# A graph-attention layer on one core: the sort loop takes an edge's position as a maximum, builds its node-range one-hots on VectorE, and runs its node products in 64-wide TensorE tiles

## The chip, the cores and the metric

The kernel runs on one NeuronCore of a Trainium2 chip. The metric is the device time of one execution in microseconds (us); lower is better. Five engines work side by side, each through its own instruction list, and meet only at semaphores: TensorE (PE, matrix products; PEld is its loading of weights), VectorE (DVE), ScalarE (ACT), GpSimd (POOL) and SyncE (SP, which only starts transfers here).

## The reference

Four attention heads over a graph of 12,500 nodes and 200,000 edges, with a residual and a layer norm.

```
def head(w1, bb1, w2, bb2, a1, aab1, a2, aab2):
    feats = jnp.maximum(x @ w1 + bb1, 0.0) @ w2 + bb2
    x_cat = jnp.concatenate([feats[row], feats[col], elem[:, None]], axis=1)
    hid = jnp.maximum(x_cat @ a1 + aab1, 0.0)
    e1 = (hid @ a2 + aab2)[:, 0]
    e1 = jax.nn.leaky_relu(e1, negative_slope=0.2)
    w = jnp.exp(e1 - jnp.max(e1))
    pooled = jax.ops.segment_sum(w[:, None] * feats[col], row, num_segments=n)
    row_sum = jax.ops.segment_sum(w, row, num_segments=n) + 1e-10
    return pooled / row_sum[:, None]
h = jax.vmap(head)(W1, b1, W2, b2, A1, ab1, A2, ab2)
x = _layernorm(x + jnp.transpose(h, (1, 0, 2)).reshape(n, -1), axis=-1)
```

Here `x` is 12500x256, `w1` 256x256, `w2` 256x64, `a1` 129x129 per head.

## The kernel before

The kernel has four stages. A short one counts edges by node range (a "window" is a range of 125 nodes, there are W = 100 of them). The **sort loop** puts the edges in the order of their windows in DRAM and, beside that, computes for all nodes the tables that the edges will need: node features, and their products with the upper and lower halves of `a1`. The **edge loop** then runs over 1664 tiles of 128 sorted edges. A last stage divides, adds the residual and normalises.

The change is in the sort loop. It has 25 full groups (and one for the tail), written as `group(g)` once for each engine; a group is 16 quarters, q = 0 to 15, that is 4 blocks of edges (b = q // 4) with 4 quarters (j = q % 4) each. A block is 16 edges on each of 125 partitions, a quarter is CH = 4 of these columns. The order of every engine's list is written by hand: the sorting work of quarter q first, then what the table `beside` puts next to it. Engines wait for each other by counting semaphores, so an engine that stands at a wait holds up all that is behind it in its list.

Sorting, for one quarter: ScalarE's `windows` (L1052, L1057) builds the one-hot of each edge's window, 100 wide, by an absolute difference and a ReLU, one block ahead. TensorE's `prefix` (L824) multiplies it by a strictly triangular matrix, to which two rows with each window's start are added; so PSUM holds, for each edge and each of the 100 windows, the place where the next edge of that window goes. VectorE's `pick` (L1399) takes the one entry that counts, by multiplying with the one-hot and summing, one instruction for each of the 4 columns. One block later `split` (L1408 to L1414), `slots` (L1420, L1424) and `chunks` (L1434) turn places into two more one-hots, and TensorE's `place` (L835) multiplies these. Three blocks later `turn_rows` (L845, L848), ScalarE's `take_rows`, VectorE's `row_ids` (L1445, L1450) and GpSimd's scatter (L696) write the block out.

Node products of the same group, 4 windows of 125 nodes: `hidden` (L858, 8 pieces, two matmuls of 500 columns each), `feats` (L867, 8 matmuls of 500 columns), and for each of the 4 windows `q_product` (L889) and `p_product` (L878), two matmuls each. Each of these is float32, and each float32 matmul shows as two records in the trace. `w2_s`, `ad_p` and `ad_q` hold the weights of two heads side by side, half of them zeros, so that one 128-row product serves two heads:

```
def feats(g, m):
    mm = pe.matmul(psum[:, 5 + q, 0:NG], w2_s[:, m, :], h_t[:, m, :], ...)
def p_product(g, w):
    for q in range(2):
        mm = pe.matmul(psum[0:WN, 5 + q, 0:HALF], f_t[:, q, at], ad_p[:, q, :], start=True, stop=True)
```

ScalarE empties `hidden` (L1092, L1099 for `feats`, L1104 and L1105 for `q_product`); VectorE's `p_sum` (L1457) empties `p_product`, and GpSimd's `split_p` (L707 to L714) splits it into three bfloat16 parts. `hidden` stands beside q = 1 to 8, `q_product` and `p_product` beside q = 10 to 15, with the last `p_product` beside q = 1 of the next group.

Of the kernel before, what the change touches and what calls it, by code (L numbers as in the profile page):

```python
# [22 lines left out]
ALU = mybir.AluOpType  # L23
# [3 lines left out]
BF16 = mybir.dt.bfloat16  # L27
# [3 lines left out]
def gnn_layer(nc, x, src, dst, weight, W1, b1, W2, b2, A1, ab1, A2, ab2, out):  # L31
# [20 lines left out]
    CHUNK_AT = KC_MAX // 2  # L52
# [38 lines left out]
    with ctx:  # L91
# [50 lines left out]
        w2_s = carve(MC * P).rearrange("p (m n) -> p m n", m=MC)  # L142
        ad_at = used[0]
        ad_p = carve(2 * HALF).rearrange("p (q n) -> p q n", q=2)
        ad_q = carve(2 * (HALF + P)).rearrange("p (q n) -> p q n", q=2)
# [35 lines left out]
        edge_win = carve_z(EC)  # L181
# [19 lines left out]
        picked = carve_z(CH * W).rearrange("p (c w) -> p c w", c=CH)  # L201
# [80 lines left out]
        s_win_dist = sem("s_win_dist")  # L282
# [201 lines left out]
        def _(sp):  # L484
# [7 lines left out]
            sp.wait_ge(s_const, 2)  # L492
            for m in range(MC):
                h, c = m // (HID // P), m % (HID // P)
                sp.dma_start(w2_s[:, m, (h % 2) * DO:(h % 2 + 1) * DO], W2[h, c * P:(c + 1) * P, :]).then_inc(s_weights, 16)
            for h in range(H):
                for u in range(2):
                    sp.dma_start([ad_p, ad_q][u][(h % 2) * DO:(h % 2 + 1) * DO, h // 2, (h % 2) * AT:(h % 2 + 1) * AT],
                                 A1[h, u * DO:(u + 1) * DO, :]).then_inc(s_weights, 16)
# [120 lines left out]
        def _(pool):  # L620
            pool.memset(w2_s, 0.0).then_inc(s_const, 1)
            pool.memset(acc[:, ad_at:ad_at + 2 * (2 * HALF + P)], 0.0).then_inc(s_const, 1)

# [12 lines left out]
            pool.wait_ge(s_const, 13)  # L636
# [6 lines left out]
            pool.wait_ge(s_const, 15)  # L643
# [12 lines left out]
            pool.tensor_copy(ad_q[:, 0, HALF:HALF + P], ident[:, :]).then_inc(s_const, 1)  # L656
            pool.tensor_copy(ad_q[:, 1, HALF:HALF + P], ident[:, :]).then_inc(s_const, 1)
            pool.wait_ge(s_const, 17)
            pool.affine_select(out=before[:, :], in_=before[:, :], pattern=[[0, P]], compare_op=ALU.is_ge,
# [127 lines left out]
        def _(pe):  # L787
            pe.wait_ge(s_const, 20)
# [103 lines left out]
            beside = {1: [(-1, p_product, 3), (0, hidden, 0)], 2: [(0, hidden, 1)], 3: [(0, hidden, 2), (0, feats, 0)],  # L892
                      4: [(0, hidden, 3), (0, feats, 1)], 5: [(0, hidden, 4), (0, feats, 2)], 6: [(0, hidden, 5), (0, feats, 3)],
                      7: [(0, hidden, 6), (0, feats, 4)], 8: [(0, hidden, 7), (0, feats, 5)], 9: [(0, feats, 6), (0, feats, 7)],
# [4 lines left out]
            def group(g):  # L899
# [9 lines left out]
                for q in range(PER * 4):  # L909
# [8 lines left out]
                    for off, product, n in beside.get(q, []):  # L918
                        if not isinstance(g, int) or 0 <= g + off < GROUPS:
                            product(g + off, n)  # L920
# [109 lines left out]
        def _(act):  # L1030
# [13 lines left out]
            act.wait_ge(s_const, 19)  # L1044
            act.wait_ge(s_tables, 1)

            def windows(g, b, j):

                n = (g * PER + b) * 4 + j
                since(act, s_pos, n - 7)  # L1050
                for c in range(j * CH, (j + 1) * CH):
                    op = act.activation(win_oh[0:EP, b % 2, c, :], iota_win[0:EP, 0, :], ACT.Abs, scale=-1.0,  # L1052
                                        bias=edge_win[0:EP, bass.ds((g * PER + b) * CB + c, 1)])
                op.then_inc(s_win_dist, 1)
                act.wait_ge(s_win_dist, n + 1)
                own = win_oh[0:EP, b % 2, j * CH:(j + 1) * CH, :].rearrange("p c w -> p (c w)")
                act.activation(own, own, ACT.Relu, scale=-1.0, bias=ones_f[0:EP, 0:1]).then_inc(s_oh, 1)  # L1057
# [43 lines left out]
            def take_q(g, w):  # L1101
                act.wait_ge(s_q_mm, g * 4 + w + 1)
                since(act, s_qf_st[w], g * 32)
                act.activation(qf_out[w][0:WN, 0:ZW].rearrange("p (q n) -> p q n", q=2), psum[0:WN, 2:4, 0:HALF], ACT.Copy)  # L1104
                act.activation(qf_out[w][0:WN, ZW:QW].rearrange("p (q r f) -> p q r f", q=2, r=2)[:, :, :, 0:DO],  # L1105
                               psum[0:WN, 2:4, HALF:HALF + P].rearrange("p q (r f) -> p q r f", r=2), ACT.Copy).then_inc(s_q_ev, 1)
# [5 lines left out]
            def group(g):  # L1112
                for q in range(PER * 4):
# [5 lines left out]
                    if live_b(g, b, 1):  # L1119
                        windows(g, b + 1, j)  # L1120
# [9 lines left out]
            for j in range(4):  # L1130
                windows(0, 0, j)
# [603 lines left out]
```

## Time and profile before

| | |
|---|---|
| median of 3 runs | 4785.53 us (4779.01 to 4790.11) |
| the profiled execution | 4788.67 us, of which the profile's span is 4786.9 us |
| busy in the span | PE 89%, DVE 91%, ACT 80%, POOL 57% |
| from the first group's start to the second's | 157.71 to 213.88 us |
| groups 1 to 23 of the sort loop | 213.88 to 1374.22 us: 1160.34 us |
| in these: busy | PE 1085.44, DVE 1036.88, ACT 948.40, POOL 822.12 us |
| from 1441.68 us to the end (edge loop and last stage) | 3345.22 us |

A share of the whole span says little about the sort loop, which is a quarter of it; the row for groups 1 to 23 is the one to read. Busy time counts the time in which at least one instruction of the engine runs. Idle time of an engine matters only where the others wait for it.

### The profile page before, as it was taken

Reading aid. Unit: us, or ns where it says so; the run is one execution under the profiler, and the core shown is the slowest. Engines: PE = TensorE matmul, PEld = TensorE weight load, DVE = VectorE, ACT = ScalarE, POOL = GpSimd, SP = SyncE. Lnnn points to the kernel's source line nnn. Section 1 sums busy time; section 2 is a strip of 40 time slices with the busy share of each in tenths; the row PEclk is TensorE's granted clock in tenths of the full one; section 3 lists DMA queues with packets and bytes.
Section 4 is the critical chain, followed back from the end, with each engine's and each line's share of the span. In section 5 each row is a group of like instructions: output and inputs, shape, how many; then the busy total and the mean of one; then the engine's idle time right before and its main releaser. Section 6 shows DMA issues by size and latency. Waiting matters only on the chain.

```text
span 4786.9 us, 131994 instructions
## 1 busy us (share of the span) xinstructions
PE 4257.4 (89%) x24114; PEld 3013.5 (63%) x24115; DVE 4332.7 (91%) x24178; ACT 3831.7 (80%) x12983; POOL 2743.9 (57%) x2886
## 2 busy tenths in 40 slices
PE   1599999999986999999999999999999999999990
PEld 1355555555555777777777777777777777777760
DVE  8789899889896999999999999999999999999988
ACT  1588887888875888888888888888888888888884
POOL 5367777677674555555555555555555555555544
PEclk9999999999998999999999999999999999999995
DMA  2133333333336777777777777777777777777757
GB/s 86 43 81 80 82 86 78 79 88 82 76 81 191 225 225 225 226 224 225 222 225 225 224 224 225 224 225 225 224 225 225 224 225 225 225 224 222 222 163 214
DMA packets 266916, 851.80 MB, mean 178 GB/s; under 512 B 107916, under 2 KB 109584, under 8 KB 266861
## 3 DMA queue, kind: packets, MB, share of 16 engines
q0 software_dynamic: 169920, 673.54, 50.6%
q1 hardware_dynamic: 63543, 160.18, 11.1%
q10 hardware_dynamic: 33398, 17.49, 1.4%
q8 instruction: 18, 0.29, 0.0%
q14 instruction: 37, 0.30, 0.0%
HBM read 739.10 MB, written 111.90 MB: 178 GB/s over the span
## 4 chain that ended last, share of the span: by engine, by line
PE 36%; ACT 26%; issue 3%; DVE 2%; DMA 1%; ACTq 0%; POOL 0%; SPq 0%; DVEq 0%; POOLq 0%
ACT z L1165 18%; PE psum L972 15%; PE psum L976 9%; PE psum L959 8%; ACT onehot L1194 3%; ACT onehot_t L1183 3%; PE psum L985 3%; ACT onehot L1198 2%; DMA p_win<-p_table 1%; PE psum L940 1%; DVE z L1692 1%; DVE z L1685 0%; PE psum L996 0%; ACT onehot L1196 0%; DVE z L1708 0%
## 5 line engine op out<-in xcount | busy, mean ns | idle before, releaser
L755 POOL DMA_INDIRECT z<-qf_table,rec x1664 | 1602.8, 963 | 1468.9 <-PE psum L959 996.7
L1165 ACT ACTIVATE z<-z 128x64 f32<-128x64 f32 x6656 | 1651.5, 336 | 0.0
L972 PE MATMUL psum<-p_win,onehot_t 128*128 x9984 | 1407.8, 275 | 93.1 <-ACT onehot_t L1183 66.5
L972 PEld LDWEIGHTS psum<-p_win,onehot_t 128*128 128x128 bf16 x9984 | 967.0, 97 | 540.0 <-issue 214.2
L959 PE MATMUL psum<-z,onehot 128*128 128x260 f32 x3328 | 1030.3, 391 | 4.7 <-DVE acc L1620 4.0
L976 PE MATMUL psum<-z,ident 128*128 128x258 f32 x3328 | 1002.7, 383 | 0.0
L1571 DVE SCALAR_TENSOR_TENSOR z<-z,a_b 128x129 f32<-128x129 f32 x3328 | 881.6, 289 | 5.9 <-issue 5.0
L1571 DVE SCALAR_TENSOR_TENSOR z<-psum,a_b 128x129 f32<-128x129 f32 x3328 | 828.2, 286 | 0.0
L1561 DVE TENSOR_TENSOR z<-z,psum 128x258 f32<-128x258 f32 x1664 | 699.6, 420 | 105.4 <-PE psum L976 105.0
L1620 DVE TENSOR_TENSOR acc<-acc,psum 125x260 f32 x1664 | 702.0, 422 | 25.3 <-PE psum L959 2.7
L696 POOL DMA_INDIRECT sorted_rows<-z x300 | 491.6, 1639 | 326.7 <-DVE z L1450 231.4
L959 PEld LDWEIGHTS psum<-z,onehot 128*128 128x128 f32 x3328 | 576.3, 190 | 92.6 <-DVE acc L1620 18.5
L1183 ACT ACTIVATE onehot_t<-psum 128x512 bf16<-128x512 f32 x416 | 243.7, 586 | 447.9 <-PE psum L985 447.9
L1194 ACT ACTIVATE onehot<-iota_row,rec 128x125 f32<-128x125 f32 x1664 | 525.8, 389 | 19.5 <-PE psum L959 8.8
L1052 ACT ACTIVATE z<-iota_win,z 125x100 bf16<-125x100 bf16 x1600 | 470.3, 369 | 56.3 <-DMA base_rows<-z 56.3
L976 PEld LDWEIGHTS psum<-z,ident 128*128 128x128 f32 x3328 | 502.1, 190 | 20.4
L1399 DVE SCALAR_TENSOR_TENSOR z<-psum,z 125x100 f32<-125x100 f32 x1600 | 320.5, 255 | 91.8 <-PE psum L824 91.5
L858 PE MATMUL psum<-acc 128*128 128x500 f32 x800 | 390.3, 611 | 5.6 <-ACT acc L1086 5.6
L1434 DVE TENSOR_TENSOR acc<-z 125x1280 bf16<-125x1280 bf16 x400 | 381.6, 954 | 0.8 <-issue 0.8
L985 PE MATMUL psum<-ident,onehot 128*128 128x128 f32 x1664 | 261.6, 280 | 56.4 <-ACT onehot L1198 56.2
L1198 ACT ACTIVATE onehot<-onehot,ones_f 128x500 f32<-128x500 f32 x416 | 298.2, 717 | 0.0
L985 PEld LDWEIGHTS psum<-ident,onehot 128*128 128x128 f32 x1664 | 191.5, 141 | 161.2 <-ACT onehot L1198 139.6
(220 smaller groups left out, 5584.5 us busy)
## 6 DMA issues: line engine op xcount, KB each, us to landing
p_table<-acc SPq DMA_DIRECT2D x100, 338.6 KB
p_win<-p_table SPq DMA_DIRECT2D x100, 338.6 KB
z<-qf_table,rec POOLq DMA_INDIRECT x1664, 4.5
qf_table<-acc SPq DMA_DIRECT2D x75, 339.5 KB
acc<-in_x_dram SPq DMA_DIRECT2D x25, 448.0 KB
z<-in_x_dram SPq DMA_DIRECT2D x20, 560.0 KB
out_dram<-z ACTq DMA_DIRECT2D x20, 560.0 KB
qf_table<-z SPq DMA_DIRECT2D x25, 339.5 KB
```

Of the source, the lines that this page charges most:

```text
L696: pool.indirect_dma_start(out=sorted_rows, out_offset=bass.IndirectOffsetOnAxis(ap=row_i[0:KB[k], (b - 3) % 2, k:k + 1], axis=0), in_=rows ...
L755: pool.indirect_dma_start(out=z_t[:, o + j, :], out_offset=None, in_=qf_table, in_offset=bass.IndirectOffsetOnAxis(ap=rec[:, o + j, 3:4].b ...
L959: pe.matmul(psum[:, 4 + j % 2, 0:H * HF], onehot[:, slot, :], z_t[:, slot, ZW:QW], start=True, stop=True)\
L972: mm = pe.matmul(to, onehot_t[:, j, :], p_flat[:, bass.ds((w % 2) * (3 * ZW) + (part * ZW + o), n)], start=(part == 0), stop=(part == 2 an ...
L976: mm = pe.matmul(z_two(slot), ident[:, :], z_t[:, slot, NA:ZW], start=False, stop=True, skip_group_check=True)
L985: mm = pe.transpose(psum[:, 6, j * P:(j + 1) * P], onehot[:, ((k + off) * SB + u * HALF_SB + j) % RING, :], ident[:, :])
L1052: op = act.activation(win_oh[0:EP, b % 2, c, :], iota_win[0:EP, 0, :], ACT.Abs, scale=-1.0, bias=edge_win[0:EP, bass.ds((g * PER + b) * CB ...
L1165: op = act.activation(z_t[:, slot, o:o + DO], z_t[:, slot, o:o + DO], ACT.Copy, scale=z_t[:, slot, o + DO:o + HF])
L1194: op = act.activation(onehot[:, oo + j, 0:WN], iota_row[:, :], ACT.Abs, scale=-1.0, bias=rec[:, oo + j, 0:1])
L1561: dve.tensor_tensor(own, own, z_one(slot), ALU.add).then_inc(s_z_added, 1)
L1571: return dve.scalar_tensor_tensor(out=own, in0=of, scalar=0.0, in1=a2_b[:, h * AT:(h + 1) * AT], op0=ALU.max, op1=ALU.mult, accum_out=e_ra ...
L1620: dve.tensor_tensor(a, a, psum[0:WN, 4 + j % 2, 0:H * HF], ALU.add).then_inc(s_acc, 1)
```

## The change

`pick` becomes one reduction: the triangular matrix gets OWN = 8192 on its diagonal, so that the entry of the edge's own window is larger than all others of its row, and a maximum over the 100 windows finds it; the constant is taken off again in `CHUNK_AT`. `windows` moves from ScalarE to VectorE: a compare of two bfloat16 tensors, for which `edge_win` is held as pairs of equal bfloat16 numbers. The weights with zeros are gone: `feats` writes the two heads of a pair to partitions 0 to 63 and 64 to 127 (two matmuls with 64 columns of weights each), `p_product` and `q_product` read the two heads' 64 partitions apart (four matmuls of half as many columns, over 64 rows each), and the two heads' results go to two banks. ScalarE's and VectorE's reads of these banks are reordered accordingly, and two fills with zeros and a wait of SP for them are dropped.

```diff
-    CHUNK_AT = KC_MAX // 2
+    OWN = 8192
+    CHUNK_AT = KC_MAX // 2 + OWN // S
...
-        edge_win = carve_z(EC)
+        edge_win = carve_z(EC).bitcast(BF16).rearrange("p (c u) -> p c u", u=2)
...
+            pool.affine_select(out=before[:, :], in_=before[:, :], pattern=[[-1, P]], compare_op=ALU.not_equal,
+                               fill=float(OWN), base=0, channel_multiplier=1).then_inc(s_const, 1)
...
-            def feats(g, m):
-                q = m // (MC // 2)
-                if m == 0:
+            def feats(g, q, c):
+                if q == 0 and c == 0:
                     since(pe, s_p_ev, g * 4)
-                pe.wait_ge(s_h_ev, g * MC + m + 1)
-                mm = pe.matmul(psum[:, 5 + q, 0:NG], w2_s[:, m, :], h_t[:, m, :], start=(m % (MC // 2) == 0), stop=(m % (MC // 2) == MC // 2 - 1))
-                if m % (MC // 2) == MC // 2 - 1:
+                pe.wait_ge(s_h_ev, g * MC + (q * 4 + c + 3))
+                for r in range(2):
+                    mm = pe.matmul(psum[r * DO:(r + 1) * DO, 5 + q, 0:NG], w2_s[:, q * 4 + r * 2 + c, :], h_t[:, q * 4 + r * 2 + c, :],
+                                   start=(c == 0), stop=(c == 1), skip_group_check=True)
+                if c == 1:
                     mm.then_inc(s_f_mm, 1)
...
                 for q in range(2):
-                    mm = pe.matmul(psum[0:WN, 5 + q, 0:HALF], f_t[:, q, at], ad_p[:, q, :], start=True, stop=True)
+                    for r in range(2):
+                        own = slice(r * DO, (r + 1) * DO)
+                        mm = pe.matmul(psum[0:WN, 5 + r, q * AT:(q + 1) * AT], f_t[own, q, at], ad_p[own, q, :], start=True, stop=True)
                 mm.then_inc(s_p_mm, 1)
...
-                    mm = pe.matmul(psum[0:WN, 2 + q, 0:HALF + P], f_t[:, q, at], ad_q[:, q, :], start=True, stop=True)
+                    for r in range(2):
+                        own = slice(r * DO, (r + 1) * DO)
+                        mm = pe.matmul(psum[0:WN, 2 + r, q * (AT + DO):(q + 1) * (AT + DO)], f_t[own, q, at], ad_q[own, q, :], start=True, stop=True)
                 mm.then_inc(s_q_mm, 1)
...
-            def windows(g, b, j):
-
-                n = (g * PER + b) * 4 + j
-                since(act, s_pos, n - 7)
-                for c in range(j * CH, (j + 1) * CH):
-                    op = act.activation(win_oh[0:EP, b % 2, c, :], iota_win[0:EP, 0, :], ACT.Abs, scale=-1.0,
-                                        bias=edge_win[0:EP, bass.ds((g * PER + b) * CB + c, 1)])
-                op.then_inc(s_win_dist, 1)
-                act.wait_ge(s_win_dist, n + 1)
-                own = win_oh[0:EP, b % 2, j * CH:(j + 1) * CH, :].rearrange("p c w -> p (c w)")
-                act.activation(own, own, ACT.Relu, scale=-1.0, bias=ones_f[0:EP, 0:1]).then_inc(s_oh, 1)
...
-                for c in range(CH):
-                    op = dve.scalar_tensor_tensor(out=picked[0:EP, c, :], in0=psum[0:EP, j % 2, c * W:(c + 1) * W], scalar=1.0,
-                                                  in1=win_oh[0:EP, b % 2, j * CH + c, :], op0=ALU.mult, op1=ALU.mult,
-                                                  accum_out=place_f[0:EP, b % 2, j * CH + c:j * CH + c + 1])
-                op.then_inc(s_pos, 1)
+                dve.tensor_reduce(place_f[0:EP, b % 2, j * CH:(j + 1) * CH], psum[0:EP, j % 2, 0:CH * W].rearrange("p (c w) -> p c w", c=CH),
+                                  AX_X, ALU.max).then_inc(s_pos, 1)
+
+            def windows(g, b, j):
+
+                n = (g * PER + b) * 4 + j
+                since(dve, s_count, n - 7)
+                dve.tensor_tensor(win_oh[0:EP, b % 2, j * CH:(j + 1) * CH, :].rearrange("p c (w u) -> p c w u", u=2),
+                                  edge_win[0:EP, bass.ds((g * PER + b) * CB + j * CH, CH), :].unsqueeze(2).to_broadcast([EP, CH, W // 2, 2]),
+                                  iota_win[0:EP, :, :].rearrange("p c (w u) -> p c w u", u=2), ALU.is_equal).then_inc(s_oh, 1)
```

Two places show how the lists of the two busiest engines change. VectorE, the first quarters of a block inside a full group, before (L1399 `pick`, L1420 and L1424 `slots`, L1434 `chunks`; `x4` are four instructions in a row):

```order
L1414 CAST z<-z 125x32
L1399 SCALAR_TENSOR_TENSOR z<-psum,z 125x100 x4
L1420 TENSOR_TENSOR z<-z 125x512
L1424 TENSOR_TENSOR z<-z 125x1536
L1434 TENSOR_TENSOR acc<-z 125x1280
L1399 SCALAR_TENSOR_TENSOR z<-psum,z 125x100 x4
```

The same place in the changed kernel (L1389 `pick`, L1396 `windows`, L1416 and L1420 `slots`, L1430 `chunks`):

```order
L1410 CAST z<-z 125x32
L1389 TENSOR_REDUCE z<-psum 125x4
L1416 TENSOR_TENSOR z<-z 125x512
L1420 TENSOR_TENSOR z<-z 125x1536
L1396 TENSOR_TENSOR z<-z,iota_win 125x400
L1430 TENSOR_TENSOR acc<-z 125x1280
L1389 TENSOR_REDUCE z<-psum 125x4
```

The four picks of a quarter have become one instruction, and one more instruction stands between it and `chunks`.

TensorE, the quarters q = 9 to 12 of a full group, before (L867 `feats`, L824 `prefix`, L835 `place`, L889 `q_product`, L878 `p_product`; a float32 matmul counts once here):

```order
L867 MATMUL psum<-acc 128x500 x2
L824 MATMUL psum<-z,before 128x400
L835 MATMUL psum<-acc,z 96x320 x4
L889 MATMUL psum<-acc 125x386 x2
L824 MATMUL psum<-z,before 128x400
L835 MATMUL psum<-acc,z 96x320 x8
L889 MATMUL psum<-acc 125x386 x2
L878 MATMUL psum<-acc 125x258 x2
```

And in the changed kernel (L867 `feats`, L894 `q_product`, L881 `p_product`; L824 and L835 as before):

```order
L867 MATMUL psum<-acc 64x500 x2
L824 MATMUL psum<-z,before 128x400
L835 MATMUL psum<-acc,z 96x320 x4
L894 MATMUL psum<-acc 125x193 x4
L824 MATMUL psum<-z,before 128x400
L835 MATMUL psum<-acc,z 96x320 x8
L894 MATMUL psum<-acc 125x193 x4
L881 MATMUL psum<-acc 125x129 x4
```

`feats` has as many matmuls with half the weight columns (four pairs of them in a group, beside q = 4, 5, 8 and 9, where single ones stood beside q = 3 to 8 and a pair beside q = 9); `q_product` and `p_product` have twice as many, each half as long.

## Rows read from the trace of the kernel before

**Rows 1.** The sort loop's groups 1 to 23: from:to, us, busy us (count) PE, PEld, DVE, ACT, POOL; clock, DMA.

```profile
213.88:1374.22 1160.34, 1085.44 (x4418) 626.17 (x4417) 1036.88 (x4693) 948.40 (x2576) 822.12 (x644) 0.96 0.37 81
```

**Rows 2.** Waits, 213.88 to 1374.22 us: who waited for whom, us, times, longest.

```profile
ACT acc L1092 <- PE psum L858: 166.1, 94, 6.0
DVE z L1399 <- PE psum L824: 64.2, 79, 1.7
...
PE psum L845 <- DVE z L1445: 34.6, 23, 2.4
PE psum L878 <- DVE acc L1457: 27.8, 40, 1.1
DVE acc L1457 <- PE psum L878: 27.7, 23, 1.2
```

**Rows 3.** Groups of instructions, 213.88 to 1374.22 us: busy, mean ns | idle before.

```profile
L1052 ACT ACTIVATE z<-iota_win,z 125x100 bf16<-125x100 bf16 x1472 | 432.8, 369 | 0.0
...
L1434 DVE TENSOR_TENSOR acc<-z 125x1280 bf16<-125x1280 bf16 x369 | 353.6, 958 | 0.0
...
L1457 DVE TENSOR_TENSOR acc<-psum,acc 125x516 f32<-125x516 f32 x92 | 63.1, 686 | 27.7 <-PE psum L878 27.7
...
L1420 DVE TENSOR_TENSOR z<-z 125x512 bf16<-125x512 bf16 x92 | 40.0, 435 | 0.0
```

**Rows 4.** Line L1434 in the same stretch: shortest/median/longest ns.

```profile
L1434 DVE TENSOR_TENSOR acc<-z x369: 812/824/1671, 213.5 to 1373.8; 125x1280 bf16<-125x1280 bf16 x185
```

**Rows 5.** Timeline of VectorE: start us, us; first pick, chunk, next first pick.

```profile
636.18 0.25 DVE L1399 SCALAR_TENSOR_TENSOR z<-psum,z 125x100 f32<-125x100 f32 x1
...
636.91 0.82 DVE L1434 TENSOR_TENSOR acc<-z 125x1280 bf16<-125x1280 bf16 x1
637.64 0.25 DVE L1399 SCALAR_TENSOR_TENSOR z<-psum,z 125x100 f32<-125x100 f32 x1
```

**Rows 6.** Timeline of GpSimd and VectorE around 609.8 us.

```profile
609.71 1.09 POOL L709 TENSOR_TENSOR acc<-acc 125x516 f32<-125x516 f32 x1
...
609.82 1.67 DVE L1434 TENSOR_TENSOR acc<-z 125x1280 bf16<-125x1280 bf16 x1
```

**Rows 7.** Two reductions of VectorE outside the loop: shortest/median/longest ns.

```profile
L1597 DVE TENSOR_REDUCE head_max<-psum x208: 271/278/280, 1531.5 to 4656.9; 4x1 f32<-4x128 f32 x104
L1293 DVE TENSOR_REDUCE z<-z x50: 605/609/614, 37.5 to 108.0; 128x256 f32 x48, 128x32 f32<-128x256 f32 x2
```

**Rows 8.** Timeline of PE in two groups: the products that the change cuts up.

```profile
601.86 1.56 PE L889 MATMUL psum<-acc 128*125 128x386 f32 x4 [0.16 <-ACT acc L1105]
603.26 1.03 PE L878 MATMUL psum<-acc 128*125 128x258 f32 x4
604.13 0.33 PE L824 MATMUL psum<-z,before 127*128 127x400 bf16 x1
...
645.37 1.84 PE L867 MATMUL psum<-acc 128*128 128x500 f32 x4
647.05 0.33 PE L824 MATMUL psum<-z,before 127*128 127x400 bf16 x1
```

**Rows 9.** Edge loop, PE: two neighbours, then the same two with L996 between.

```profile
2003.15 0.60 PE L976 MATMUL psum<-z,ident 128*128 128x258 f32 x2
...
2003.59 0.60 PE L959 MATMUL psum<-z,onehot 128*128 128x260 f32 x2
...
2014.03 0.60 PE L976 MATMUL psum<-z,ident 128*128 128x258 f32 x2
...
2014.91 0.68 PE L959 MATMUL psum<-z,onehot 128*128 128x260 f32 x2
```

**Rows 10.** Edge loop, PEld: four weight loads of float32 in a row.

```profile
2012.21 0.42 PEld L985 LDWEIGHTS psum<-ident,onehot 128*128 128x128 f32 x4 [0.40 <-ACT onehot L1198]
```

**Rows 11.** Before the loop and in its first group: timeline.

```profile
16.47 1.83 DVE L1264 SCALAR_TENSOR_TENSOR z<-z 125x1600 f32<-125x1600 f32 x1
...
173.37 3.70 PE L858 MATMUL psum<-acc 128*128 128x500 f32 x4 [5.64 <-ACT acc L1086]
```

More of the change, by code:

```diff
@@ L141, in gnn_layer @@
         w1_s = carve(KC * H * HID).rearrange("p (k h n) -> p k h n", k=KC, h=H)
[L142 to L145, printed above, removed]
+        w2_s = carve(MC * DO).rearrange("p (m n) -> p m n", m=MC)
+        ad_p = carve(2 * AT).rearrange("p (q n) -> p q n", q=2)
+        ad_q = carve(2 * (AT + DO)).rearrange("p (q n) -> p q n", q=2)
         ab1_b = carve(ZW)
@@ L281, in gnn_layer @@
         s_scat = sem("s_scat")
-        s_win_dist = sem("s_win_dist")
         s_win_iota = sem("s_win_iota")
@@ L655, in _ @@
             pool.wait_ge(s_weights, N_W)
-            pool.tensor_copy(ad_q[:, 0, HALF:HALF + P], ident[:, :]).then_inc(s_const, 1)
-            pool.tensor_copy(ad_q[:, 1, HALF:HALF + P], ident[:, :]).then_inc(s_const, 1)
+            pool.wait_ge(s_row_field, 1)
+            for r in range(2):
+                own = slice(r * DO, (r + 1) * DO)
+                pool.wait_ge(s_const, 15 + r)
+                pool.tensor_copy(ad_q[own, :, AT:AT + DO], ident[own, own].unsqueeze(1).to_broadcast([DO, 2, DO])).then_inc(s_const, 1)
             pool.wait_ge(s_const, 17)
+            pool.affine_select(out=before[:, :], in_=before[:, :], pattern=[[-1, P]], compare_op=ALU.not_equal,
+                               fill=float(OWN), base=0, channel_multiplier=1).then_inc(s_const, 1)
+            pool.wait_ge(s_const, 18)
             pool.affine_select(out=before[:, :], in_=before[:, :], pattern=[[0, P]], compare_op=ALU.is_ge,
@@ L787, in _ @@
         def _(pe):
-            pe.wait_ge(s_const, 20)
+            pe.wait_ge(s_const, 19)
             def count_windows(g):
@@ L888, in q_product @@
                 for q in range(2):
-                    mm = pe.matmul(psum[0:WN, 2 + q, 0:HALF + P], f_t[:, q, at], ad_q[:, q, :], start=True, stop=True)
+                    for r in range(2):
+                        own = slice(r * DO, (r + 1) * DO)
+                        mm = pe.matmul(psum[0:WN, 2 + r, q * (AT + DO):(q + 1) * (AT + DO)], f_t[own, q, at], ad_q[own, q, :], start=True, stop=True)
                 mm.then_inc(s_q_mm, 1)
-            beside = {1: [(-1, p_product, 3), (0, hidden, 0)], 2: [(0, hidden, 1)], 3: [(0, hidden, 2), (0, feats, 0)],
-                      4: [(0, hidden, 3), (0, feats, 1)], 5: [(0, hidden, 4), (0, feats, 2)], 6: [(0, hidden, 5), (0, feats, 3)],
-                      7: [(0, hidden, 6), (0, feats, 4)], 8: [(0, hidden, 7), (0, feats, 5)], 9: [(0, feats, 6), (0, feats, 7)],
+            beside = {1: [(-1, p_product, 3), (0, hidden, 0)], 2: [(0, hidden, 1)], 3: [(0, hidden, 2)],
+                      4: [(0, hidden, 3), (0, feats, 0, 0)], 5: [(0, hidden, 4), (0, feats, 0, 1)], 6: [(0, hidden, 5)],
+                      7: [(0, hidden, 6)], 8: [(0, hidden, 7), (0, feats, 1, 0)], 9: [(0, feats, 1, 1)],
                       10: [(0, q_product, 0)], 11: [(0, q_product, 1), (0, p_product, 0)], 12: [(0, q_product, 2)],
@@ L917, in group @@
                             place(g, b, part)
-                    for off, product, n in beside.get(q, []):
+                    for off, product, *n in beside.get(q, []):
                         if not isinstance(g, int) or 0 <= g + off < GROUPS:
-                            product(g + off, n)
+                            product(g + off, *n)
             sort_loop(pe, group)
@@ L1129, in _ @@
             base_rows(0, 0)
-            for j in range(4):
-                windows(0, 0, j)
             sort_loop(act, group)
@@ L1263, in _ @@
             dve.wait_ge(s_edge_step, 5)
-            dve.scalar_tensor_tensor(out=edge_win[0:EP, :], in0=ua, scalar=float(W), in1=ta, op0=ALU.mult, op1=ALU.add).then_inc(s_edge_step, 1)
+            dve.scalar_tensor_tensor(out=edge_win[0:EP, :, :], in0=ua.unsqueeze(2).to_broadcast([EP, EC, 2]), scalar=float(W),
+                                     in1=ta.unsqueeze(2).to_broadcast([EP, EC, 2]), op0=ALU.mult, op1=ALU.add).then_inc(s_edge_step, 1)
             dve.wait_ge(s_edge_step, 6)
@@ L1470, in group @@
                         slots(g, b)
+                    if live_b(g, b, 1):
+                        windows(g, b + 1, j)
                     if j == 3 and live_b(g, b, -3):
@@ L1477, in group @@
                             work(g + off, w)
+            for j in range(4):
+                windows(0, 0, j)
             sort_loop(dve, group)
```

32 lines of the change are left out of this document (14 added, 18 removed).

## The prediction

> **What bounds the kernel now.** I read the busy times by stretch first. In groups 1 to 23 of the sort loop, 1160.34 us or 50.45 us for one group, TensorE is busy for 1085 us and VectorE for 1037 us, ScalarE for 948 us [rows 1]: no engine is idle for long, and two are close to full. The view of the waits says which of them the others wait for [rows 2]. ScalarE waits 166 us for TensorE's `hidden`, so a faster ScalarE only waits longer. VectorE waits 64.2 us for `prefix` and 27.7 us for `p_product`, together 91.9 us. TensorE waits 34.6 us for `row_ids` (in front of `turn_rows`) and 27.8 us for `p_sum` (in front of the next `p_product`), together 62.4 us, and for ScalarE hardly at all.
>
> So the loop has two bounds that follow each other within a group. While `hidden`, `feats` and the first `q_product`s stand in TensorE's list, TensorE runs without a gap and VectorE waits for it. Late in the group, where `p_sum` and GpSimd's `split_p` come, VectorE falls behind and TensorE waits, in front of two of the four `p_product`s. A change pays in the first part by TensorE's time and in the second by VectorE's. If TensorE got much shorter, the loop would stop at VectorE's own time: 1160.3 - 91.9 = 1068 us, as no wait for TensorE would be left.
>
> **The change, part by part.**
>
> *ScalarE* loses `windows`, of which L1052 alone is 433 us [rows 3]. ScalarE is off the path in the full groups, so this is worth nothing there. In group 0 it is: there TensorE stands 5.64 us in front of its first `hidden`, because ScalarE builds the one-hots of two blocks before it empties the transposes [rows 11]. That wait goes: -5.6 us, once.
>
> *VectorE, `pick`.* Four picks now take from 636.18 to 636.91 us, 0.73 us for a quarter [rows 5]. The new reduction reads 4 x 100 numbers from PSUM; no row shows that shape. Two rows that read float32 from PSUM give a slope: 128 numbers take 278 ns [rows 7], 516 take 686 ns [rows 3], that is 1.05 ns each, so 400 take about 564 ns. An instruction lets the next one in before its end: L1434 is 0.82 us long, but the next starts 0.73 us after it [rows 5], 0.09 us earlier. That leaves 0.48 us. The other reduction row takes 609 ns for 256 numbers into 32 results [rows 7], 196 ns over that line (413 ns), or 6 ns a result; 4 results make 0.02 us more: 0.50 us. Scaled by its numbers alone, that row would give 609 x 400 / 256 = 952 ns, the upper bound, 0.86 us after the overlap; its segments are of 8 numbers, the new ones of 100, so I take 0.50 us. `pick` saves 0.23 us a quarter.
>
> *VectorE, `windows`.* 400 bfloat16 numbers by the same kind of compare, with the same pairs, as `chunks` (1280 numbers, median 824 ns [rows 4]) and `slots` (512 numbers, 435 ns [rows 3]): 0.507 ns a number, so 378 ns, and 0.29 us after the overlap. But such instructions are sometimes held up: a `chunks` that begins 0.1 us after GpSimd's L709 takes 1.67 us [rows 6]. Over all, its mean is 958 ns against the median of 824 [rows 3, 4]: 0.13 us lost on each. The picks that read PSUM go on meanwhile. I give `windows` the same 0.13 us, so 0.42 us; the lower bound is 0.29 us.
>
> Together VectorE pays 0.42 - 0.23 = 0.19 us more for a quarter, between 0.06 us with no hold-up and 0.55 us at the reduction's upper bound. Groups 1 to 23 have 368 quarters: +70 us on 1068 makes a floor of 1138 us, with 0.06 us 1090 us.
>
> *TensorE, `feats`.* Two matmuls now take from 645.37 to 647.05 us, 1.68 us, as four passes of 0.42 us [rows 8]; a group has four such pairs, 6.7 us. The new ones have the same number of passes and columns, in halves of the array. No row shows two matmuls in different halves. Nothing overlapping: 6.7 us; the two halves wholly side by side: 3.4 us. I take the middle, which is what order would give: the two passes of one matmul share a half and must follow each other, so only the second pass of the first and the first of the second can run side by side, three steps instead of four, 5.0 us. That is -1.7 us a group. The Trainium skill, page TensorE: Matmul & The Clock Gate, Part 3 (Packing small matmuls), has matmuls in different tiles start about 4 ns apart and end in their order, measured on other shapes; by it a pair would take 3 x 0.42 = 1.26 us, close to the middle, and no run here shows it yet.
>
> *TensorE, `q_product` and `p_product`.* A `q_product` takes from 601.86 to 603.26 us, 1.40 us; a `p_product` 0.87 us [rows 8]. The new ones have eight passes of half the columns, so one after another they take the same. Side by side they are limited by loading: each pass needs its own weights, and four float32 loads in a row take 0.42 us [rows 10], so eight take 0.84 us. `p_product` can gain nothing from that; `q_product` lies between 0.84 and 1.40 us, and I take 0.90 us, as three eighths of the passes overlap by the rule above: -0.5 us each.
>
> Against it stands the change of the array's division. The one product here that uses only a few rows is L996 in the edge loop. Its neighbours start 0.44 us apart without it and 0.88 us apart with it [rows 9], for two passes of 4 columns. Their two loads are 0.21 us, so 0.23 us is left for going into that division and out again. Each of the eight `p_product`s and `q_product`s has it. It could be as low as 0, and as high as 0.44 us where the first load isn't hidden either. The Trainium skill, page TensorEngine Tiling (Array Packing), section Tiling Modes, says that a change of the mode drains the engine, whatever the mode; by it the four `feats` pairs would pay as well, 0.9 us a group or 21 us in all, which would put TensorE's path at 1146 us instead of the 1125 us below; L996 agrees, but it shows a tile of few rows only.
>
> TensorE's part of the path in a group: `feats` -1.7, four `q_product`s 4 x (-0.5 + 0.23) = -1.1, two `p_product`s +0.46 (the other two stand where it waits for VectorE and has time), and in that late part four quarters of VectorE's 0.19, +0.8. Sum -1.5 us, or -35 us for 23 groups: 1125 us. VectorE's floor is higher, 1138 us, so VectorE ends last: **-22 us** in these groups.
>
> *Before the loop*, L1264 writes its result twice, 1.83 us now [rows 11], so about +1.8 us on VectorE's chain; the dropped fills ran on GpSimd beside this chain, which doesn't wait for them, and count as nothing. Group 0 gains 5.6 us, as said.
>
> Sum: -22 - 5.6 + 1.8 = -26 us. The profiled execution took 4788.7 us (its span 4786.9 plus 1.8), so 4762.9; it lies 3.1 us over the median of the runs, so I say **4760 us**. Under 0.2%, some 10 us, a measurement of this kernel can't be told from no change.
>
> **The rivals.**
>
> *The halves take turns* (chance 0.25). No matmuls overlap. Then `feats` gains nothing, `q_product` and `p_product` only pay: 6 x 0.23 + 0.8 = +2.2 us a group, with 0.44 us +3.4 us. Over 23 groups +50 to +79 us, less 4: 4830 to 4860 us. For it: no row shows two matmuls at once. Against it: the halves share no weights and no output. It decides from the point where the eight switches cost more than `feats` and `q_product` give back, about 0.5 us each.
>
> *GpSimd holds up the new one-hots* (0.12). The mechanism is that of rows 6: each `windows` now stands right before `chunks`, so a quarter has two places to wait for GpSimd instead of one, and the reduction in PSUM, which could go on, has got shorter. If the mean hold-up is not 0.13 us but half of the longest, (1.671 - 0.824) / 2 = 0.42 us [rows 4], VectorE pays 0.48 us a quarter: 1068 + 177 = 1245 us, +85 us, so 4865 us. It turns to a loss at (1160 - 1068) / 368 = 0.25 us a quarter, 0.06 us over what I take: VectorE's slack is thin.
>
> *It gains more* (0.08): no hold-up and the halves wholly side by side. TensorE: -3.3 - 1.1 + 0.46 + 0.2 = -3.7 us a group, 1075 us, so VectorE's 1090 us stands: -70 - 4 makes 4712 us.
>
> *Nothing moves* (0.13): gains of TensorE and losses of VectorE cancel within 10 us; VectorE at 0.25 us a quarter does that.
>
> **The numbers.** My own case has 0.42, with 4735 to 4775 us. The range for 8 times in 10 leaves out the upper ends of the two slow rivals and the lowest of the large gain: 4715 to 4842 us. Faster by over 0.2%: 0.42 + 0.08 = 0.50. Within: 0.15, as some of the slow cases end there. Slower: 0.35.
>
> **What would show it.** In the profile of the changed kernel, the reduction at about 0.58 us and `windows` at 0.38 us median with a mean near 0.5; `feats` pairs 1.25 us apart, `q_product` about 1.1 and `p_product` about 1.1 us from its start to that of the next work; TensorE waiting more for VectorE and VectorE's waits for `prefix` below 40 us; ScalarE's busy time in groups 1 to 23 down by more than L1052's 433 us; group 0 about 7 us shorter. I am wrong if `feats` still takes 1.68 us, if `windows` has a mean over 0.5 us, or if VectorE's busy time in groups 1 to 23 grows by more than 92 us.

## The result, and the profile after

The changed kernel takes 4720.59 us (median of 4 runs, 4719.31 to 4722.43), the kernel before 4787.41 us in the same comparison (4 runs, 4779.01 to 4790.11): a ratio of 0.9863, with a 95% interval of 0.9851 to 0.9875. It is faster by 66 us. The forecast had the sign, and the time lies in its range near the lower end (4715 us), but it had 26 us for the size.

The profiled span goes from 4786.9 to 4720.6 us. By stretches:

| stretch | before | after | difference | forecast |
|---|---|---|---|---|
| ahead of the first group | 157.71 | 159.04 | +1.3 | +1.8 |
| group 0 | 56.17 | 43.66 | -12.5 | -5.6 |
| groups 1 to 23 | 1160.34 | 1102.83 | -57.5 | -22 |
| the rest | 3412.7 | 3415.1 | +2.4 | 0 |

The view of busy times by stretch of the changed kernel, group 0 and then groups 1 to 23 (from:to, length, busy us of PE, PEld, DVE, ACT, POOL with their counts, then clock, DMA share, GB/s):

```profile
159.04:202.70 43.66, 35.93 (x167) 18.92 (x167) 30.96 (x68) 12.51 (x24) 4.93 (x6) 0.97 0.24 72
202.70:1305.53 1102.83, 977.47 (x5155) 546.99 (x5153) 1074.26 (x2485) 337.70 (x736) 870.28 (x642) 0.94 0.39 86
```

Against [rows 1], VectorE is up by 37 us, TensorE down by 108, ScalarE down by 611. VectorE is idle for 1102.83 - 1074.26 = 28.6 us only. The waits in the same stretch:

```profile
ACT acc L1085 <- PE psum L858: 501.5, 184, 10.3
...
PE psum L845 <- DVE z L1441: 52.8, 23, 2.7
...
PE psum L824 <- DVE z L1389: 36.6, 56, 1.1
...
PE psum L881 <- DVE acc L1453: 28.7, 34, 1.2
...
DVE z L1420 <- DVE z L1416: 11.3, 45, 0.3
```

Both waits of VectorE for TensorE of [rows 2], 91.9 us, are gone, and TensorE now waits for VectorE in three places, 118 us (52.8 in front of `turn_rows`, 36.6 of `prefix`, 28.7 of `p_product`), where these were 34.6, 7.3 and 27.8 us before: VectorE ends last, as forecast. VectorE's lines (busy us, mean ns | idle before):

```profile
L1430 DVE TENSOR_TENSOR acc<-z 125x1280 bf16<-125x1280 bf16 x369 | 337.9, 916 | 0.0
L1389 DVE TENSOR_REDUCE z<-psum 125x4 f32<-125x400 f32 x368 | 207.8, 565 | 0.0
L1396 DVE TENSOR_TENSOR z<-z,iota_win 125x400 bf16<-125x400 bf16 x368 | 161.4, 439 | 0.0
```

The reduction's 565 ns is the 564 ns of the forecast. `windows` has a mean of 439 ns, and `chunks` has fallen from 958 ns [rows 3] to 916. A hold-up is here the time by which an instruction lasts longer than the others of its line, and its bare duration the time without that. VectorE's timeline, one quarter without hold-up, and then one beside GpSimd's `split_p`, with GpSimd's own timeline under it:

```profile
610.41 0.57 DVE L1389 TENSOR_REDUCE z<-psum 125x4 f32<-125x400 f32 x1
610.89 0.36 DVE L1396 TENSOR_TENSOR z<-z,iota_win 125x400 bf16<-125x400 bf16 x1
611.17 0.82 DVE L1430 TENSOR_TENSOR acc<-z 125x1280 bf16<-125x1280 bf16 x1
611.90 0.57 DVE L1389 TENSOR_REDUCE z<-psum 125x4 f32<-125x400 f32 x1
...
628.27 0.63 DVE L1396 TENSOR_TENSOR z<-z,iota_win 125x400 bf16<-125x400 bf16 x1
628.82 1.67 DVE L1430 TENSOR_TENSOR acc<-z 125x1280 bf16<-125x1280 bf16 x1
```

```profile
628.66 1.15 POOL L707 CAST acc<-acc 125x516 bf16<-125x516 f32 x1
629.89 1.56 POOL L709 TENSOR_TENSOR acc<-acc 125x516 f32<-125x516 f32 x1
```

In the first quarter starts lie 0.48, 0.28 and 0.73 us apart: a `pick` of 0.48 and a `windows` of 0.28 us, both within 0.02 us of what was forecast without hold-ups.

TensorE's timeline in one group, each product and the work behind it:

```profile
602.81 1.06 PE L867 MATMUL psum<-acc 128*64 128x500 f32 x4
603.80 0.34 PE L824 MATMUL psum<-z,before 127*128 127x400 bf16 x1
...
619.51 0.92 PE L894 MATMUL psum<-acc 64*125 64x193 f32 x8
620.37 0.34 PE L824 MATMUL psum<-z,before 127*128 127x400 bf16 x1
...
622.50 0.61 PE L881 MATMUL psum<-acc 64*125 64x129 f32 x8
623.04 0.34 PE L824 MATMUL psum<-z,before 127*128 127x400 bf16 x1
```

Here a `feats` pair takes 0.99 us, a `q_product` 0.86, a `p_product` 0.54, where [rows 8] have 1.68, 1.40 and 0.87: all three are shorter, by about two fifths. Over groups 1 to 23 the medians from a product's first start to that of the next work are 0.99, 0.81 and 0.59 us, before 1.68, 1.40 and 0.87. The single records show how: the passes of the two halves start in pairs, 0.007 us apart in the median.

### The profile page after: what moved, and what is told of

Read it like the earlier page. It is cut to its first block, busy times and chain, and to the rows that moved or that the text cites. A ratio compares the mean times of both kernels' runs of the same rounds, so it can differ in the third digit from the quotient of the medians.

```text
span 4720.6 us, 127787 instructions
## 1 busy us (share of the span) xinstructions
PE 4146.8 (88%) x24914; PEld 2929.9 (62%) x24915; DVE 4374.0 (93%) x21778; ACT 3167.1 (67%) x10983; POOL 2796.3 (59%) x2885
## 4 chain that ended last, share of the span: by engine, by line
PE 37%; ACT 28%; issue 3%; DVE 2%; DMA 0%; ACTq 0%; POOL 0%; DVEq 0%; SPq 0%; POOLq 0%
ACT z L1155 19%; PE psum L977 15%; PE psum L981 9%; PE psum L964 8%; ACT onehot L1184 3%; ACT onehot_t L1173 3%; PE psum L990 3%; ACT onehot L1188 2%; PE psum L945 1%; DVE z L1693 1%; DVE z L1686 0%; PE psum L1001 0%; ACT onehot L1186 0%; DVE z L1709 0%; DVE z L1704 0%
## 5 line engine op out<-in xcount | busy, mean ns | idle before, releaser
L696 POOL DMA_INDIRECT sorted_rows<-z x300 | 539.9, 1800 | 221.7 <-DVE z L1446 122.0
L1085 ACT ACTIVATE acc<-psum,acc 128x500 f32<-128x500 f32 x200 | 135.7, 679 | 540.8 <-PE psum L858 540.8
L858 PE MATMUL psum<-acc 128*128 128x500 f32 x800 | 404.1, 629 | 0.0
L1430 DVE TENSOR_TENSOR acc<-z 125x1280 bf16<-125x1280 bf16 x400 | 364.6, 912 | 0.0
L835 PE MATMUL psum<-acc,z 125*96 125x320 bf16 x1600 | 284.3, 311 | 0.0
```

The lines of the kernel that those rows point to most:

```text
L696: pool.indirect_dma_start(out=sorted_rows, out_offset=bass.IndirectOffsetOnAxis(ap=row_i[0:KB[k], (b - 3) % 2, k:k + 1], axis=0), in_=rows ...
L858: mm = pe.matmul(psum[:, 2 + m % 2, 0:NG], w1_s[:, k, h, c * P:(c + 1) * P], x_t[:, k, :], start=(k == 0), stop=(k == KC - 1))
```

## The experiments

Two questions were open: whether the halves of TensorE's array really run side by side, and what VectorE's price is made of. Each run is compared with the kernel before on its own chip, as a ratio with its 95% interval.

**1. The change without the tiles** (`no_tiles`): `feats`, `q_product` and `p_product` as before, with the zeros in the weights.

```
-                for r in range(2):
-                    mm = pe.matmul(psum[r * DO:(r + 1) * DO, 5 + q, 0:NG], w2_s[:, q * 4 + r * 2 + c, :], ...)
+                mm = pe.matmul(psum[:, 5 + q, 0:NG], w2_s[:, m, :], h_t[:, m, :], ...)
```

> The change without its TensorE part: maximum and one-hots on VectorE as in the changed kernel, node products as before. Theory A (both parts are needed: the tiles take TensorE off the path, and VectorE then ends last): TensorE's path is as long as before and VectorE's is a little longer, so groups 1 to 23 stay at 1155 to 1175 us (1160 before, 1103 after) and only group 0 gains some 10 us; 4775 to 4795 us. Theory B (the gain comes from the shorter VectorE work and the freed ScalarE, the tiles are beside the path): nearly all of the 66 us remains, 4720 to 4740 us.

Measured: 4794.47 us, ratio 1.0019 (1.0010 to 1.0029).

```profile
205.93:1381.91 1175.98, 1081.82 (x4417) 631.86 (x4416) 1079.25 (x2484) 339.94 (x736) 847.20 (x644) 0.95 0.37 80
```

What follows, as theory A had it (the loop 1 us over its range): alone, the reduction and the one-hots on VectorE gain nothing. VectorE has 42 us more than in [rows 1], the loop is 15.6 us longer, and group 0 is 8.9 us shorter (47.24 us), since ScalarE has less ahead of its first PSUM work.

**2. The tiles alone** (`tiles_only`): `pick` as four instructions and `windows` on ScalarE, as before.

```
-                dve.tensor_reduce(place_f[...], psum[0:EP, j % 2, 0:CH * W]..., AX_X, ALU.max).then_inc(s_pos, 1)
+                for c in range(CH):
+                    op = dve.scalar_tensor_tensor(out=picked[0:EP, c, :], in0=psum[0:EP, j % 2, c * W:(c + 1) * W], ...)
+                op.then_inc(s_pos, 1)
```

> The kernel before with the 64-wide products alone; picks and one-hots as before. Theory A: VectorE's own 1068 us (1160 less its 92 us of waits for TensorE) becomes the bound of groups 1 to 23, with ScalarE busy for 948 us close behind, so 1070 to 1100 us, and the whole takes 4695 to 4730 us: as fast as the full change or faster. Theory B: TensorE was not the bound, 4770 to 4790 us. The pairs of products of feats should stand 1.0 us apart instead of 1.68.

Measured: 4698.57 us, ratio 0.9822 (0.9806 to 0.9838), so faster than the whole change.

```profile
210.37:1282.04 1071.67, 963.29 (x5155) 541.93 (x5153) 1026.19 (x4693) 937.88 (x2572) 801.97 (x642) 0.95 0.41 88
```

What follows: the tiles carry all of the gain. The loop stands 3 us above the 1068 us that the prediction had as VectorE's floor, so TensorE's new path is no longer than this loop's 1072 us.

**3. Tiles and reduction, one-hots on ScalarE** (`act_windows`): the call leaves VectorE's list (the lines with a minus) for ScalarE's (the same lines with a plus), where `windows` is again the absolute difference and the ReLU.

```
-                    if live_b(g, b, 1):
-                        windows(g, b + 1, j)
+                    if live_b(g, b, 1):
+                        windows(g, b + 1, j)
```

> The changed kernel with the one-hots back on ScalarE, as before; maximum on VectorE and tiles stay. Theory A (VectorE ends last in the changed kernel): VectorE loses 368 x 0.28 us bare, some 105 to 135 us of groups 1 to 23, so the loop falls from 1103 us to between ScalarE's busy time (338 + 664 = about 1000 us) and 1050 us; group 0 takes some 8 us more again; 4650 to 4690 us. Rival (the freed ScalarE is what paid): the loop goes back up, 4750 us or more.

Measured: 4668.39 us, ratio 0.9758 (0.9742 to 0.9774), the fastest of the kernels that leave nothing out, 52 us under the change. Its busy times, and what TensorE waits for ScalarE:

```profile
209.67:1253.93 1044.26, 937.09 (x5154) 530.36 (x5152) 952.71 (x2117) 938.36 (x2573) 822.25 (x642) 0.97 0.42 90
```

```profile
PE psum L895 <- ACT acc L1112: 45.3, 68, 0.9
```

What follows: VectorE's busy times of runs 2 and 3 and of the change give each edit's price, with what it does to the hold-ups of its neighbours. The reduction takes away 1026.19 - 952.71 = 73.5 us, 0.20 us a quarter (forecast 0.23). The one-hots add 1074.26 - 952.71 = 121.6 us, 0.33 us a quarter (forecast 0.42). Moving them is the part of the change that loses.

**4. Both products of a pair in the same half** (`one_half`): as many passes, loads and columns as in the change, and the same tile shapes, but nothing that could run side by side.

```
-                    mm = pe.matmul(psum[r * DO:(r + 1) * DO, 5 + q, 0:NG], ...)
+                    mm = pe.matmul(psum[c * DO:(c + 1) * DO, 5 + q, 0:NG], ...)
...
-                        mm = pe.matmul(..., f_t[own, q, at], ad_q[own, q, :], start=True, stop=True)
+                        mm = pe.matmul(..., f_t[0:DO, q, at], ad_q[0:DO, q, :], start=True, stop=True)
```

> The changed kernel, but the two products of a pair use the same half of the array (the other half's rows or output columns are not computed, so features of two heads are mixed and the other heads' left out): as many products, columns and loads, nothing side by side. If the halves run side by side in the changed kernel, feats goes from 1.0 to 1.7 us a pair, q_product from 0.86 to about 1.4 and p_product from 0.54 to about 0.9 us, 6 us of TensorE a group, of which its idle 5.4 us a group take the larger part: 4735 to 4785 us. If they never ran side by side, nothing changes: 4721 us.

Measured: 4870.29 us, ratio 1.0179 (1.0162 to 1.0196); the loop takes 1245.52 us. TensorE's timeline, the same three products:

```profile
606.52 1.89 PE L867 MATMUL psum<-acc 128*64 128x500 f32 x4
608.34 0.34 PE L824 MATMUL psum<-z,before 127*128 127x400 bf16 x1
...
626.53 1.57 PE L894 MATMUL psum<-acc 64*125 64x193 f32 x8
628.03 0.34 PE L824 MATMUL psum<-z,before 127*128 127x400 bf16 x1
...
630.82 1.04 PE L881 MATMUL psum<-acc 64*125 64x129 f32 x8
631.80 0.34 PE L824 MATMUL psum<-z,before 127*128 127x400 bf16 x1
```

What follows: 1.82, 1.50 and 0.98 us against 0.99, 0.86 and 0.54 us in the change. The halves run side by side, loads included: two halves take 0.54 to 0.57 of the time of one used twice. One half used twice takes 0.14, 0.10 and 0.11 us longer than the undivided products of [rows 8], with the same columns in all. That is taken here as the price of going into the division and out again; in the two products with twice as many, shorter passes it may hold something of these too. The time was longer than this run's expectation; the rival "the halves take turns" had 4830 to 4860 us for just this case, and that was the better sum, though 10 us short. TensorE's granted clock was 0.91 of full speed in this loop and 0.94 in the change, so a part of the time may be the clock's; no run separates it.

**5. GpSimd's split on 4 columns** (`short_split`): the four instructions of `split_p` stay, nearly empty.

```
-                pool.tensor_copy(p_out[0:WN, b, 0:ZW], pf).then_inc(s_p_hi, 1)
+                pool.tensor_copy(p_out[0:WN, b, 0:4], pf[:, 0:4]).then_inc(s_p_hi, 1)
```

> The changed kernel, but GpSimd's four instructions of split_p work on 4 columns instead of 516; the rest of the parts of the edge products' table is zero, which this run leaves out. Theory: VectorE's own list ends last, and what it loses beyond the plain durations are the moments in which GpSimd's tensor instructions hold it up. Then windows' mean falls from 439 to about 360 ns, chunks' from 916 to about 825, and VectorE's busy time in groups 1 to 23 from 1074 us by 63 us or more; the loop falls from 1103 us to 980 to 1035 us, and the whole to 4600 to 4660 us. Rival: the hold-ups come from GpSimd's scatter, which stays as it is. Then both means stay within 15 ns of their values, and the loop changes by less than 15 us: 4705 to 4725 us.

Measured: 4553.35 us, ratio 0.9507 (0.9491 to 0.9523).

```profile
199.36:1148.41 949.05, 916.57 (x5154) 518.19 (x5153) 880.93 (x2486) 337.28 (x736) 601.14 (x645) 1.00 0.46 100
```

Its lines, shortest/median/longest ns, `windows` and `chunks`, and under them `pick`, `windows` and `chunks` of the change:

```profile
L1397 DVE TENSOR_TENSOR z<-z,iota_win x369: 351/357/368, 199.1 to 1148.1; 125x400 bf16<-125x400 bf16 x185
...
L1431 DVE TENSOR_TENSOR acc<-z x369: 814/821/830, 199.3 to 1148.4; 125x1280 bf16<-125x1280 bf16 x185
```

```profile
L1389 DVE TENSOR_REDUCE z<-psum x368: 556/566/576, 203.6 to 1304.8; 125x4 f32<-125x400 f32 x184
...
L1396 DVE TENSOR_TENSOR z<-z,iota_win x368: 349/358/784, 204.1 to 1305.2; 125x400 bf16<-125x400 bf16 x184
...
L1430 DVE TENSOR_TENSOR acc<-z x369: 810/820/1719, 202.0 to 1305.5; 125x1280 bf16<-125x1280 bf16 x185
```

What follows: the medians are the same, and with GpSimd's tensor work cut short neither `windows` nor `chunks` is ever longer than its median by more than 11 ns. VectorE is busy for 193 us less, since the other lines lose their hold-ups too, and the loop is 154 us shorter, further than the expectation went. TensorE is busy for 61 us less with the same work, at a granted clock of 1.00 of full speed instead of 0.94, which can be a part of the loop's 154 us. It is no part of VectorE's 193 us, whose medians did not move. The scatter, unchanged, holds up neither of the two lines.

**6. Each one-hot built twice** (`twice_windows`), the second time into a buffer of its own, with a wait for that buffer that is always over.

```
+                since(dve, s_again, n)
+                dve.tensor_tensor(again[0:EP, :, :]..., edge_win[...]..., iota_win[...]..., ALU.is_equal).then_inc(s_again, 1)
```

> The changed kernel with each one-hot of windows built twice, the second time into a buffer that nobody reads; all outputs stay. Theory: VectorE's list ends last, so every us given to it lengthens the loop. 368 more instructions of 0.28 us (bare) to 0.36 us (with hold-ups) in groups 1 to 23 make +103 to +132 us, and with group 0 and the prologue 4830 to 4860 us. Rival: TensorE's path sets the end and VectorE has slack. Then the loop grows by less than 50 us: under 4775 us.

Measured: 4839.55 us, ratio 1.0108 (1.0091 to 1.0125). The busy times, and VectorE's lines (L1398 `windows`, L1402 its copy, L1436 `chunks`, L1447 `row_ids`):

```profile
203.28:1421.92 1218.64, 1021.50 (x5154) 574.29 (x5153) 1190.95 (x2853) 337.28 (x736) 844.96 (x644) 0.88 0.36 77
```

```profile
L1436 DVE TENSOR_TENSOR acc<-z 125x1280 bf16<-125x1280 bf16 x368 | 377.7, 1026 | 0.0
L1402 DVE TENSOR_TENSOR z<-z,iota_win 125x400 bf16<-125x400 bf16 x369 | 222.2, 602 | 0.0
...
L1398 DVE TENSOR_TENSOR z<-z,iota_win 125x400 bf16<-125x400 bf16 x368 | 167.4, 455 | 0.0
...
L1447 DVE SCALAR_TENSOR_TENSOR z<-z 128x101 f32<-128x101 f32 x276 | 82.6, 348 | 0.0
```

What follows: VectorE's busy time grows by 116.7 us and the loop by 115.8 us: VectorE ends last. The copy has a mean of 602 ns, where its median is 361, but `row_ids` has a mean of 348 ns, where the change has 573: the hold-up has moved to another instruction.

**7. Two of the split's four instructions on ScalarE** (`act_casts`), the casts; the subtractions stay on GpSimd.

```
-                pool.tensor_copy(p_out[0:WN, b, 0:ZW], pf).then_inc(s_p_hi, 1)
+                act.activation(p_out[0:WN, b, 0:ZW], p_f[0:WN, b, :], ACT.Copy).then_inc(s_p_hi, 1)
```

> The changed kernel with the two casts of split_p (L707, L712) on ScalarE, which is idle for two thirds of the loop; the two subtractions stay on GpSimd, and nothing is left out. Theory: any of GpSimd's tensor instructions holds VectorE up while it runs. The casts are 158 of the four instructions' 398 us in groups 1 to 23, so about 40% of the hold-ups go: VectorE's excess over its median durations falls from 210 to about 130 us, and the loop from 1103 to 1015 to 1040 us, the whole to 4630 to 4660 us. First rival: only the two-operand subtractions hold it up; then the excess stays near 200 us and the loop within 15 us of 1103, 4705 to 4730 us. Second rival: ScalarE, which now waits in its list for GpSimd's subtraction, empties PSUM late; then TensorE's waits for ScalarE rise above 60 us and the loop is longer than 1103 us, over 4725 us.

Measured: 4697.06 us, ratio 0.9820 (0.9804 to 0.9836). Busy times, and two new waits:

```profile
199.72:1279.20 1079.48, 976.31 (x5155) 550.87 (x5153) 1026.82 (x2485) 439.78 (x920) 722.64 (x460) 0.93 0.41 88
```

```profile
ACT acc L1106 <- POOL acc L706: 111.8, 59, 3.7
...
PE psum L840 <- ACT z L1059: 49.4, 23, 6.6
```

What follows: VectorE is busy for 47 us less, and its excess over its medians falls from 210 to 163 us (how it is summed stands below): so the casts hold it up as well, but by a quarter of the whole and not by their 40% of GpSimd's time. That the subtractions weigh more is not shown apart, since they also run at other moments now, and longer (135.0 and 124.5 us against 121.8 and 117.8). Only 23 us reach the loop, and the time misses the theory's 4630 to 4660 us: ScalarE's second cast (L1106) now stands 112 us in its list for GpSimd's subtraction (L706), and TensorE's `turn_rows` (L840) waits 49 us for ScalarE, which is the second rival's mechanism at a smaller size.

**8. One quarter in four of the one-hots on VectorE** (`mixed`), the other three on ScalarE, whose list has the same call with `j != 2`.

```
-                    if live_b(g, b, 1):
+                    if j == 2 and live_b(g, b, 1):
                         windows(g, b + 1, j)
```

> The changed kernel with windows shared out: VectorE builds the third quarter of each block (j = 2) as in the change, ScalarE the other three as in the kernel before. Theory: with all of windows on ScalarE (the run of that arrangement: loop 1044 us, VectorE 953, ScalarE 938, TensorE 937 us busy) what is lost over VectorE's own list is ScalarE being late for TensorE (45 us in front of q_product). ScalarE gets 92 quarters of 1.63 us back, 788 us, and that wait goes; VectorE pays 92 times 0.25 to 0.33 us, 976 to 983 us. The loop falls to 1010 to 1035 us and the whole to 4635 to 4660 us. Rival: the gap belongs to VectorE's and GpSimd's chain late in the group and stays; then VectorE's 23 to 30 us are added and the whole is 4670 to 4695 us.

Measured: 4673.09 us, ratio 0.9769 (0.9755 to 0.9782).

```profile
208.71:1257.03 1048.32, 951.27 (x5154) 536.58 (x5153) 979.21 (x2211) 786.49 (x2114) 821.81 (x639) 0.96 0.41 90
```

```profile
PE psum L885 <- DVE acc L1474: 40.6, 22, 5.2
...
PE psum L898 <- ACT acc L1116: 23.6, 46, 0.6
...
DVE acc L1474 <- POOL acc L715: 20.9, 9, 5.2
```

What follows: busy times came as expected, and TensorE's wait for ScalarE fell from 45 to 24 us, but it was not what set the end. `p_product` now waits 40.6 us for `p_sum`, which itself waits 20.9 us for GpSimd's split: the rival's mechanism, and its range of time. The interval overlaps that of run 3, so sharing out gains nothing more.

## Why the prediction was right in its sign and wrong in its size

**VectorE ends last: right.** Its waits for TensorE are gone, and a longer (run 6) or a shorter list (runs 3 and 5) moved the loop: one for one where VectorE was the only bound, and less where another engine came next.

**VectorE's price: this is the step that failed.** The prediction paid 0.19 us a quarter, +70 us on a floor of 1068 us. Measured are 1102.83 - 1068.4 = 34.4 us, 0.094 us a quarter, half. To see where the hold-ups lie, sum over VectorE's groups of instructions their count times (mean - median), as for `chunks` 369 x (916 - 820) ns = 35.4 us:

| groups 1 to 23 | excess over the medians |
|---|---|
| before | 174 us |
| the change | 210 us |
| one-hots twice | 229 us |
| one-hots on ScalarE | 180 us |
| the split's casts on ScalarE | 163 us |
| the split cut to 4 columns | 15 us |

With this, VectorE's price in groups 1 to 23 comes apart as follows (us; `pick` and bare `windows` from each start to the next):

| part | forecast | measured |
|---|---|---|
| `pick`, 0.73 to 0.50 us, measured 0.728 to 0.484 | -85 | -90 |
| `windows`, bare, 0.29 us, measured 0.275 | +107 | +101 |
| `windows`, held up | +48 | +30 |
| `chunks`, held up less than before (49 to 35) | 0 | -14 |
| VectorE's other lines, held up more | 0 | +20 |
| the second of `slots` waiting for the first | 0 | -10 |
| not traced | 0 | -3 |
| sum | +70 | +34 |

The wait of `slots` was this in the kernel before, and is 11.3 us in the change:

```profile
DVE z L1424 <- DVE z L1420: 21.2, 87, 0.3
```

So three things were mis-sized, by 12, 11 and 10 us. The hold-ups rose by 36 us in all and not by 48: the sentence "I give `windows` the same 0.13 us" takes a hold-up for a property of an instruction, so that one more instruction brings one more hold-up. The two bare durations were each right within 0.02 us, but both new ones were taken too long, and 0.03 us a quarter makes 11 us. And VectorE's wait in its own list got shorter by 10 us, which the floor of 1068 us held as fixed; why is open.

That hold-ups are mostly GpSimd's, and not the instruction's, runs 5 and 6 show: with the split cut short they are nearly gone, and 369 more instructions on VectorE raise them by 19 us, although the copy alone has 369 x (602 - 361) = 89 us of them. A new instruction stands in for a neighbour that would have waited.

The Trainium skill, page SBUF — State Buffer, section SBUF: two separate sides, has a rule for this: VectorE and GpSimd share one pair of ports, and where a VectorE instruction with two inputs in SBUF meets a GpSimd instruction that reads SBUF, whoever starts first holds the pair for its whole instruction, while the other is blocked. The trace agrees in what it shows: `windows` and `chunks`, with two inputs in SBUF, are held up to 784 and 1719 ns, while the reduction, which reads PSUM, stays within 576 ns of a median of 566.

**Group 0: right in its place, too small.** Forecast -5.6 us, measured -12.5. It is two gains: without the tiles the group is 8.9 us shorter (run 1), with the tiles alone 3.6 us (run 2: 52.61 us), and 8.9 + 3.6 is 12.5. That the two add up so well is in part luck, since TensorE's granted clock in group 0 was 0.81 of full speed in run 2 and 0.97 in the change. The row of a wait gave the first wait alone; the prediction counted neither the later ones, 8.2 us in three waits of TensorE's `prefix` for ScalarE's one-hots, nor the tiles there, where VectorE's floor does not yet cover TensorE.

**TensorE: too careful in both terms, and this hid behind VectorE's price.** Three steps instead of four were taken for `feats` (1.25 us), because the passes were thought to follow each other in order; they start in pairs, so two steps were right (0.99 us with the switch of the division). The loads were taken as one row of eight (0.84 us a product); the eight of a `p_product` take 0.57 us, two at a time. Going in and out of the division was taken at 0.23 us from the edge loop and is 0.10 to 0.14 in run 4. By the prediction's terms TensorE gains 4 x 0.43 + 4 x 0.27 = 2.8 us a group from `feats` and `q_product` and loses 0.23 us on a `p_product`; measured in the groups shown are 4 x 0.69 + 4 x 0.54 = 4.9 us, and a `p_product` gains 0.33. The prediction's path for TensorE was 1125 us, and with VectorE's measured 0.094 us a quarter in it still 1115 us, more than the 1103 us measured: had TensorE's terms been right, it would have ended last and some 12 of the 35 us by which these groups beat the forecast would not have come. With the products as short as they are, VectorE's list covers the rest, and it shows as TensorE's 118 us of waits. The page on tiling that the prediction cited (the Trainium skill, TensorEngine Tiling (Array Packing), Tiling Modes) says that every change of the mode drains the engine; run 4 agrees, as the `feats` pairs pay too (0.14 us), which the prediction's sum left out.

**Ahead of the loop: right** (+1.3 against +1.8 us). The +2.4 us of the rest, which begins with the last full group and the tail, were not looked into.

**The rivals.** "The halves take turns" is refuted for the change by run 4, which makes its case and lands 10 us above its range. "GpSimd holds up the new one-hots" named a real mechanism, but priced it as something that comes new with each `windows`, while most of it was there already. "It gains more" was nearest in its number, 4712 us, by luck: its halves were side by side, as measured, but its other premise, no hold-up, was not met, with 210 us of them.

## What to carry to other kernels

When the mean of a line's durations lies above their median, look for the neighbour that causes it and charge the hold-up once, to that neighbour's work, not to each instruction that happens to meet it. When the change relieves one engine, read what the next one's list amounts to without waits, and ask of each other edit whether it adds to that list: here a move from an engine with time to the one that ended last cost 52 us of the gain. An edit that is right for the old bound can be wrong for the new one, so its parts are worth timing apart.

## What was not expected of the hardware

Float32 products, two passes each, in the two 64-wide halves of the array overlap almost wholly, weight loads included: 0.99 us for a pair against 1.82 us in one half. And GpSimd, the least busy engine on the page before, costs VectorE 193 us in 23 groups with `split_p`: 193 / 92 = 2.1 us of hold-up for each split of 398 / 92 = 4.3 us of GpSimd's own time in the change (398 us is the sum of its four lines there). How much of this a kernel that keeps the whole split can get back stays open; run 7 got 23 us of it.
